# A ring of 28 slots in place of 16 for gathered messages, in a graph network on one core

### What does this kernel compute?

```python
weight = jnp.einsum('rb,bio->rio', comp_l, bases_l)
h = jnp.einsum('ni,rio->nro', x, weight)
msg = h[src, etype]                                   # one row of 128 for each edge
seg = dst * R + etype
cnt = jax.ops.segment_sum(jnp.ones(...), seg, num_segments=N * R)
norm = 1.0 / jnp.maximum(cnt[seg], 1.0)
agg = jax.ops.segment_sum(msg * norm[:, None], dst, num_segments=N)
return agg + x @ root_l + bias_l                      # then batch norm and relu, but after the last layer
```

### Which lines change?

The ring of messages has `MV` = 28 slots in place of 16. The first 16 lie where they lay, in `area`; twelve more lie in `edge_area` from column 3200 to 4736, the room of `sorted_keys` (columns 3200 to 4224). So GpSimd waits, before the first gather, until the sorted keys have been written to DRAM. The semaphores `visit_in` become 28, and a gather waits for the visit 28 before it. The ring of selections stays at 16.

```diff
-MV = 16
+MV = 28
 SV = 16
...
-        msg = area[:, 4096:4096 + MV * D].rearrange("p (b d) -> p b d", d=D)
+        slots = [area[:, 4096 + j * D:4096 + (j + 1) * D] for j in range(16)] + [edge_area[:, 4 * EC + j * D:4 * EC + (j + 1) * D] for j in range(MV - 16)]
...
                 if k == 0:
                     pool.wait_ge(visits_ready, 1)
+                    pool.wait_ge(keys_written, 16 * CHUNKS)
                 for v in range(NV):
                     n = visits(k, v)
                     if n >= MV:
 
                         pool.wait_ge(visit_summed, n - MV + 1)
-                    g.indirect_dma_start(out=msg[:, n % MV, :], out_offset=None, in_=msg_table,
+                    g.indirect_dma_start(out=slots[n % MV], out_offset=None, in_=msg_table,
                                          in_offset=bass.IndirectOffsetOnAxis(ap=visit_src[:, v:v + 1], axis=0)).then_inc(visit_in[n % MV], 16)
...
-                        t.matmul(psum[:, banks[c % len(banks)], at:at + W2], msg[:, n % MV, :], visit_sel[:, n % SV, :],
+                        t.matmul(psum[:, banks[c % len(banks)], at:at + W2], slots[n % MV], visit_sel[:, n % SV, :],
                                  start=v % 2 == 0, stop=v % 2 == 1).then_inc(visit_summed, 1)
```

### Where does the old version spend its time?

How to read it: one execution, slowest core, us unless ns; L and a number is a source line. 1 busy time by engine, 2 the same in 40 slices (tenths; PEclk the granted TensorE clock), 3 DMA queues, 4 the chain that set the end, 5 groups by cost and what they waited for, 6 DMA issues and landing times.

```text
span 5582.5 us, 69443 instructions
## 1 busy us (share of the span) xinstructions
PE 3927.8 (70%) x14157; PEld 1991.4 (36%) x14158; DVE 3297.7 (59%) x8928; ACT 1107.6 (20%) x1906; POOL 2694.3 (48%) x2646
## 2 busy tenths in 40 slices
PE   7017676766667776776677876667777659989797
PEld 3003333333333333333333333333333334434343
DVE  8965545444345666666666466666666666364564
ACT  4000000000013333333333333333333330000000
POOL 0566667666643666666665166666666600000000
PEclk9556666566678889889989989998989979989898
DMA  6011111111124333333343533333433339879795
GB/s 224 2 30 46 46 46 45 47 46 47 46 98 161 117 119 115 119 117 118 117 120 117 205 116 117 117 118 118 121 117 119 118 100 304 289 238 301 229 301 169
DMA packets 415396, 716.67 MB, mean 128 GB/s; under 512 B 97727, under 2 KB 321268, under 8 KB 414747
## 3 DMA queue, kind: packets, MB, share of 16 engines
q1 hardware_dynamic: 330774, 544.92, 28.8%
q0 software_dynamic: 84096, 166.09, 11.9%
q10 hardware_dynamic: 130, 1.20, 0.1%
HBM read 431.85 MB, written 279.93 MB: 128 GB/s over the span
## 4 chain that ended last, share of the span: by engine, by line
PE 43%; issue 20%; DVE 11%; SPq 8%; another core or an unknown queue 6%; POOL 6%; DMA 3%; ACT 3%; DVEq 1%; ACTq 0%; POOLq 0%
PE psum L905 13%; PE psum L939 7%; PE psum L940 7%; PE psum L892 7%; SPq L455 4%; PE psum L882 4%; POOL area L577 4%; SPq L456 4%; PE psum L853 3%; POOL key_list L547 3%; ACT bufE L625 2%; DMA area<-msg_table,visit_src 1%; DVE agg_and L1602 1%; DVE area L1572 1%
## 5 line engine op out<-in xcount | busy, mean ns | idle before, releaser
L577 POOL DMA_INDIRECT area<-msg_table,visit_src x2490 | 2514.6, 1010 | 1565.0 <-issue 583.0
L905 PE MATMUL psum<-area 128*128 128x256 f32 x4980 | 1878.8, 479 | 379.6 <-DMA area<-msg_table,visit_src 136.0
L905 PEld LDWEIGHTS psum<-area 128*128 128x128 f32 x4980 | 1027.8, 234 | 811.9 <-issue 541.6
L1602 DVE TENSOR_TENSOR agg_and<-agg_and,psum 128x256 f32 x1245 | 522.3, 420 | 1336.0 <-PE psum L905 604.5
L625 ACT CAST bufE<-psum 128x512 f16<-128x512 f32 x1507 | 881.9, 585 | 1782.7 <-PE psum L892 765.8
L892 PE MATMUL psum<-bufE,carry 128*128 128x512 f16 x1506 | 650.0, 432 | 777.8 <-issue 445.9
L1572 DVE TENSOR_SCALAR area<-iota,agg_and 128x256 f32<-128x256 f32 x2490 | 882.8, 416 | 18.0 <-ACT agg_and L641 12.6
L939 PE MATMUL psum<-area,edge_area 128*128 128x512 f16 (+1 forms) x1911 | 691.2, 369 | 78.6 <-DVE edge_area L1629 75.3
L940 PE MATMUL psum<-area,edge_area 128*128 128x512 f16 (+1 forms) x1911 | 690.4, 369 | 0.0
L892 PEld LDWEIGHTS psum<-bufE,carry 128*128 x1506 | 147.9, 98 | 1509.4 <-issue 1503.6
L882 PE MATMUL psum<-bufE 128*128 128x512 f16 x1507 | 630.4, 418 | 0.7 <-issue 0.7
(11 more groups left out here) (324 smaller groups left out, 1843.6 us busy)
## 6 DMA issues: line engine op xcount, KB each, us to landing
area<-counts SPq DMA_DIRECT2D x252, 896.0 KB, 4.5
counts<-bufE SPq DMA_DIRECT2D x1507, 128.0 KB
msg_table<-area SPq DMA_DIRECT2D x147, 512.0 KB, 2.6
area<-msg_table,visit_src POOLq DMA_INDIRECT x2490
agg_and<-counts SPq DMA_DIRECT2D x162, 128.0 KB, 4.4
area<-counts SPq DMA_DIRECT2D x21, 224.0 KB, 2.9
bufE<-inv_sqrt SPq DMA_DIRECT2D x2, 1568.0 KB, 10.0
out<-cur SPq DMA_DIRECT2D x12, 256.0 KB
```

The costliest lines, as they stand in the source:

```text
L577: g.indirect_dma_start(out=msg[:, n % MV, :], out_offset=None, in_=msg_table, in_offset=bass.IndirectOffsetOnAxis(ap=visit_src[:, v:v + 1] ...
L905: t.matmul(psum[:, banks[c % len(banks)], at:at + W2], msg[:, n % MV, :], visit_sel[:, n % SV, :], start=v % 2 == 0, stop=v % 2 == 1).then ...
L1602: v.tensor_tensor(to, to, psum[:, banks[c % len(banks)], at:at + W2], ALU.add).then_inc(visit_added, 1)
```

### How fast was the old version?

| | |
|---|---|
| time, median of 3 | 5576.33 us (5562.8 to 5577.24) |
| the profiled execution's own time | 5584.22 us, span 5582.5 us |
| TensorE busy (granted clock 0.83 on average) | 3927.8 us, 70% |
| VectorE busy | 3297.7 us, 59% |
| GpSimd busy | 2694.3 us, 48% |
| ScalarE busy | 1107.6 us, 20% |
| the gathers (L577), 2490 of them | 2514.6 us, 1010 ns each |

### Did it help?

Run time stayed within half a per cent, up by 0.25%.

| | before | after |
|---|---|---|
| time, median of 23 runs each | 5569.22 us (5547.35 to 5579.58) | 5584.18 us (5571.85 to 5591.82) |
| ratio | | 1.0025, 95% interval 1.0017 to 1.0032 |
| the profiled execution's own time, span | 5584.22 us, 5582.5 us | 5585.46 us, 5583.7 us |

The change makes the kernel 15.0 us slower by the medians. The two profiled executions differ by 1.2 us only, since that of before lies 15 us above its median.

What follows compares the result with a forecast made beforehand. The prediction took gather issue and neighbours' stalls to bound layer 0, and visits sharing TensorE with block counting to bound layers 1 and 2. Gains of 0 and no visible added cost summed to 0: 5575 us, range 5560 to 5591.

Steps and rivals of the forecast that it cites:

- TensorE never lacks a message in layers 1 and 2: Layers 1 and 2: TensorE waits at the carry matmul (222.6 and 154.7 us), never for a gather; gain 0.
- layer 0 gains nothing: Layer 0: the issue of gathers, one every 1.44 us, and stalls of its neighbours set the time; gain 0.
- A place in the ring is always free: Layer 0: the ring isn't full, as gathers lead visits by 10 at most in samples every 10 us.
- both layers' starts hang on tables and the count plan, not on messages: Starts of layers 1 and 2: they wait for tables and the count plan, so a longer ring gives 0.
- The slower end that was named: Layers 1 and 2: bursts of 12 more gathers delay count stores, 29 us, 5605 us; chance of slower 0.08.
- The forecast of 5575 us: Whole kernel: no change beyond scatter, 5560 to 5591 us, with chance 0.85 of staying within 0.3%.
- the wait for the keys costs nothing: Before the first gather: the keys' writes end about 20 us earlier, so the new wait is already met.

### Why the prediction of no change was wrong

**What happened.** The change costs 0.25% (5569.2 to 5584.2 us), and the main cause is the longer lead in layers 1 and 2. With the 28 slots in place, the kernel took 5585.5 us with a lead of 28 in these two layers alone, and in the same series 5574.6 us with a lead of 16 everywhere and 5571.6 us with 28 in layer 0 alone: 11 and 14 us less (against both together 12 us, 4 to 17 by resampling the single runs). The kernel before took 5568.4 us there, so 3 to 6 of the 15 us go with the slots and not with the lead. With a lead of 6 in these layers the kernel before, its 16 slots kept, took 0.9972 of its time.

The traces show the cost at the start of a layer. There GpSimd gains its lead by issuing gathers without a pause, one in 1.25 us, and while it does, the other engines' steps come late, and with them the count of blocks that TensorE, ScalarE and SyncE's queue share: SyncE needs 6.4 to 9.1 us from one store to the next, where it is mostly 1 to 2.5 us later on, ScalarE waits for the store and TensorE for ScalarE. At the start of layer 2 this run has 34 gathers in place of 20; TensorE begins 9 visits in 50 us in place of 19, and 6 counted blocks are stored in place of 14. With a lead of 6 no gap between stores is over 4.3 us, and 26 visits are begun.

**By stage.** From the traces, in us (layer 1 and 2 each from the end of the layer before to its own end):

| | layer 1 | layer 2 |
|---|---|---|
| lead 16 there, four traces (two of before) | 1447.0, 1435.5, 1441.6, 1441.7 | 1437.2, 1432.4, 1433.1, 1442.0 |
| lead 28 there, three traces (two of the changed kernel) | 1442.1, 1438.9, 1437.2 | 1446.6, 1446.5, 1447.4 |

Layer 2 is 10.6 us longer on average (1446.8 against 1436.2), and the longest with 16 is 4.5 us under the shortest with 28; few traces, but none crosses over. Visit 50 of it comes 113 to 115 us after the first gather in place of 97 to 100, and of these some 15 us about 5 are given back at the end: with the gathers issued early, the last 29 visits take 35 to 38 us in place of 40 to 42. Layer 1 isn't longer (1439.4 against 1441.5): most of its run falls into a time when TensorE waits for VectorE's plan anyway, visit 50 comes 120 to 121 us after the first gather in place of 115 to 117, and the rest of the layer gives that back. Layer 0 takes 1218.5 to 1221.4 us in six of the seven traces and 1207.4 in one (28 slots, lead 16 throughout), so it scatters by as much as the layers compared here. The hops take 1026 to 1028 us in all of them.

**Point by point.**
- That TensorE never lacks a message in layers 1 and 2, so that a longer ring has nothing to give: right. It made 399 visits by 2400 us with a lead of 28, and 400 with 16.
- That layer 0 gains nothing: right (1219.9 to 1218.5 us), but the reason was read too strongly from one trace. "A place in the ring is always free" was read from a lead of 10 at most, in samples every 10 us; with more slots the lead there reached 28. It doesn't matter, since a gather issued every 1.44 us paces the layer.
- **The step that failed: that twelve more gathers ahead of need cost nothing, because "both layers' starts hang on tables and the count plan, not on messages".** They hang on the plan and on the count, and just these are held up while gathers are issued. The evidence was in the trace of before: a wait of 7.30 and one of 5.91 us at the carry matmul of layer 2's start, the first within the run of 20 gathers, the second from its end on. The issue of a gather was taken as free for all but GpSimd; but with the lead of 28 SyncE's stores came 6.4 to 9.1 us apart in this stretch.
- The slower end that was named, more gathers delaying the count stores, had the right place and sign. Its size, a tenth of ScalarE's wait for stores in both layers (29 us), was a guess, and its form was off: in layer 1 this wait stayed at 143.4 us (143.3), and the loss that the traces show sits in the first 50 us of layer 2. What comes late there is SyncE's issuing, with the DMA engines busy for 22% of the time against 39% in the middle of a layer.
- The forecast of 5575 us was for a kernel before at 5576.3 us; its median over more runs is 5569.2 us. That the measured 5584.2 us lies inside the stated 5560 to 5591, and the change inside 0.3%, is owed to the width of both and not to the argument, whose sum was 0.
- That the wait for the keys costs nothing: right, the first gather came at 405.9 us (406.8).

**What stays open.** With the 28 slots in place the kernel took 1.0014 (1.0005 to 1.0022) with the lead held at 16, and 1.0008 (0.9999 to 1.0017) with the longer lead in layer 0 alone. That part of the loss, 3 to 6 us by the medians, is not in the starts, which look as before; whether it is the second tensor, the twelve semaphores, the wait for the keys or something else wasn't tried. With 28 for the first 60 visits of layers 1 and 2 alone, then a lead of 16, the time was 1.0014 too, not the change's 1.0022 in that series. The intervals overlap, so how the cost of the lead divides between the start and the rest of the layer isn't settled by timing. And the time doesn't simply grow with the lead: with one that began at 16 and grew slowly to 28 the kernel took 1.0046, 19 us more than the change, though its layers started as before. In its trace the visits in which the lead grew took 8 to 14 us more in each layer, and layer 1 lost as much again behind them; the mechanism of either isn't known.

### What carries over to other kernels?

A deeper ring is worth what the reader lacks, so look first whether the reader ever waits for it; where it doesn't, a longer lead only moves issue work forward, and here that wasn't free for the neighbours. Try the lead shorter as well: here six gathers ahead in place of 16 gave 0.28%, more than the whole change lost. And when two profiled executions differ by less than their kernels' medians do, compare stages over several traces of each before explaining anything.

### What did the runs show of the hardware?

- While GpSimd issues indirect DMAs back to back (0.94 us each, 0.30 us between), another engine may go at about one instruction in 1.40 us until GpSimd pauses. SyncE's queue did so at the start of layer 2, six instructions to a store. But issuing without a pause isn't enough for it: with a lead of 6, GpSimd issued 17 gathers in a row from 3143.5 us, in 25.3 us, and SyncE issued 14 stores meanwhile; the gathers took 1.20 us each on average there, against 0.97 in the 34 of the changed kernel. In the middle of the layers runs of 12 to 15 gathers are found in the traces of leads 6, 16 and 28 alike, at 8 to 12 stores in 17 to 21 us. What decides who is held up isn't shown. In layer 0 of the changed kernel it was TensorE, here with small matmuls of 0.26 us whose weight loads lie between them, so that a pair takes 2.8 us:

```profile
454.82 0.26 PE L869 MATMUL psum<-bufD 125*49 125x128 f16 x1 [2.53 <-issue]
457.62 0.26 PE L869 MATMUL psum<-bufD 125*49 125x128 f16 x1 [2.54 <-issue]
460.42 0.26 PE L869 MATMUL psum<-bufD 125*49 125x128 f16 x1 [2.54 <-issue]
```

  By which path the issue of gathers reaches the others isn't shown. The view of DMA queues has no packet of an instruction queue between 436 and 480 us, only gathers. The Trainium skill ("Runtime: NRT & Kernel Launch", section "Instruction fetch mechanics") says that instructions come in blocks over a DMA queue of the sequencer and that this is mostly hidden; as no block landed in this stretch, such a fetch in progress isn't what the trace shows there. At the start of layer 2 of the changed kernel, from 3183 to 3219 us, two packets of an instruction queue landed, too few for every step to wait for one.
- The 0.94 us of a gather is not its transfer. The Trainium skill ("Perfetto Trace Analysis", section "DMA Instruction — SWDGE (GPSIMD)") puts the end of such a record at the last descriptor written, not at the data's arrival. The trace agrees: the record's median was the same 944 ns in layers whose DMA load differed from 46 to 115 GB/s.
- With a lead that may reach 28 in layer 0, TensorE's granted clock there was 0.68 on average in place of 0.64, and the median of the whole kernel's went from 0.834 to 0.843. It bought nothing (with it in layer 0 alone the kernel took 1.0008 of the time before), because GpSimd paces that layer. Why the clock rose wasn't followed. At layer 2's start the opposite was seen: 0.80 granted in the first 50 us at a lead of 16, 0.67 at 28, with TensorE idle in waits of 5 to 9 us.
